# All lists of all engines in another order, in a two-layer kernel on eight cores

## The chip, the cores and the metric

The kernel runs on the 8 NeuronCores of one Trainium2 chip, each core with its own data and with no exchange between them. The metric is device time in microseconds (us) of the slowest core. Before the change three runs have a median of 306.57 us (306.46 to 307.67).

## What is computed

Input x has 4 sequences of 2048 tokens with 256 channels, in float32. Two layers follow each other.

```python
x = x + L0_attn(layernorm(x))       # linear attention, 8 heads of 32 channels, one q = k = v projection
#   feat = elu(x@Wq) + 1;  KV = feat^T (q/L);  Z = 1/(feat . Ksum + eps);  msg = (feat KV Z L) @ Wm
#   x + layernorm(msg)*g1+b1 + layernorm(relu(msg@W1)@W2)*g2+b2
x = x + L0_ffn(layernorm(x))        # routed attention, E = 8 experts, D = 128
#   logits = normalised(x) @ normalised(sim) - sigmoid(gates);  m = logits > 0 (or the best 2)
#   q, k, v = sum over experts e of m[:, e] * (x @ proj[e])
#   attn = softmax(causal(q k^T / sqrt(D))) @ v
#   final = sum over e of (m*routing)[:, e] * (attn @ o_proj[e])
```

## The kernel before

Two cores share a sequence of 16 tiles of 128 tokens: each makes keys and values for all 16 tiles, and queries and outputs for 8 of them, every other one. A pair of tiles is one of its own and one of the other core's. Products are made in three passes of high and low parts (`product`, L108), so one step `expert` is 6 matmuls, `hidden` or `message` or `mlp` 12.

Three stages follow each other, and each engine (TensorE, VectorE, ScalarE, GpSimd) runs in every stage through a list of step names written out by hand in the file. `plan` turns a list into steps and `run` issues them one after the other; a step first waits on semaphores for what it needs. The order of the lists is the whole schedule: nothing reorders at run time, and an engine that waits in one step holds up all behind it. The lists are:

- first stage (`stage1`, `*_FIRST`): layer norm statistics of x, projection to q in 8 units of two tiles (`turn`, `high`, `low`, `project_q`, `scaled_queries`), features (`negatives`, `exps`, `features`), their sums (`values_keys`), and folded weights (`fold_weights`, `fold_copy`, `fold_gw`, `fold_g`).
- second stage (`stage2`): passes over 8 pairs of tiles. Pass 0 runs `*_START`, pass 1 `*_NEXT`, passes 2 to 5 `*_PLAN`, passes 6 to 8 `*_END` (TensorE has none for 8). A word `name+k:i` in pass b is step i of `name` for pair b+k; words for pairs that don't exist are skipped. So pass b combines the experts of pair b, while pair b+2 goes through `message`, `hidden` and `mlp` and pair b+3 through `den`, `scale_features` and `f_transpose`.
- third stage (`stage3`, `*_ATTEND`): the rest of the attention scores (`score`, `exp`), turning the probabilities (`turn`), values (`value`, `keep`) and the output projection (`out`). `out:p:r` is done by VectorE, or by ScalarE and GpSimd together, by fixed tables; a word in the list of an engine that has no part in it does nothing.

The steps that the rows and the prediction touch:

- `expert:k` (TensorE) writes one of four PSUM banks, with bank k % 4 for k under 12 and banks 2 and 3 in turn from 12 on; `combine:k` (VectorE, L1399) adds it into `acc` with the mask as factor. An expert waits for the combination that last read its bank. Even k are tiles of 384 columns, odd k of 256. Expert 0 and 1 are opened by `begin:0` and `begin:1` (ScalarE, L1204), which need the mask (`router:6`), and expert 4 and 5 wait for these.
- `hidden`, `mlp` (TensorE) with `hidden_high` (L1152) and `hidden_low` (L1319) between them; `f_transpose` with `f_high` and `f_low` (L1262), for which `hidden` waits; `den:0` to `den:2` (VectorE, L1250, L1254, L1258), for which GpSimd's `scale_features` waits; `centre`, which waits for GpSimd's `add_message`.
- `qk_transpose` (TensorE, L1546 and L1547) turns keys and queries of a finished pair, `qk_high` (ScalarE, L1212, L1213) and `qk_low` (VectorE, L1405, L1407) split them. All pairs use the same PSUM bank for it, so a `qk_transpose` waits for the `qk_low` before it. `last_turn` is `qk_transpose` of pair 7, in the third stage.
- `attend:0` to `attend:8` are early scores, 0 to 3 in pass 6 and 4 to 8 in pass 7: TensorE makes them, VectorE takes the maximum (L1239 to L1245), and ScalarE the exponentials (L1142), the first of which in a slot waits for the maximum over the whole slot.
- `score:7` to `score:10` are one slot: `exp:7` to `exp:10` (L1783) wait for the maximum that VectorE makes in `score:10` (L1826). `out:1:4` waits for `exp:10`, since it reuses the banks of the scores.

Of the kernel before, what the change touches and what calls it, by code (L numbers as in the profile page):

```python
# [2065 lines left out]
```

## Time and profile before

| | us |
|---|---|
| median of three runs | 306.57 |
| the profiled execution | 308.17 |
| its span, first to last instruction, slowest core (2) | 306.6 |
| spans of the eight cores | 303.9 to 306.6 |
| TensorE busy | 286.5 (93%) |
| VectorE busy | 225.5 (74%) |
| GpSimd busy | 169.4 (55%) |
| ScalarE busy | 121.2 (40%) |

The profiled execution took 1.6 us more than the median, and 1.6 us of it lie outside the span. Engines in the rows: PE is TensorE, DVE VectorE, ACT ScalarE, POOL GpSimd, SP the queue that issues DMAs. Times count from the span's start on core 2.

### The profile page before, as it was taken

How to read it: one execution, taken by the hardware profiler on the slowest of the kernel's cores; microseconds unless marked ns; L12 is line 12 of the kernel's file. 1: busy time of each engine (PE TensorE's matmuls, PEld its weight loads, DVE VectorE, ACT ScalarE, POOL GpSimd, SP SyncE). 2: the span in 40 equal slices, each digit the busy share in tenths (PEclk: the TensorE clock that was granted, in tenths of full speed). 3: DMA queues.
4: the chain of work that ended last, by engine and by line, in shares of the span. 5: the costliest groups of instructions: out<-in, count | busy, mean ns of one | idle time of the engine just before them, and what ended most of it. 6: DMA issues, size and time to landing. Idle time of an engine off the chain costs nothing.

```text
span 306.6 us, 7361 instructions; the slowest of 8 cores (303.9 to 306.6 us)
## 1 busy us (share of the span) xinstructions
PE 286.5 (93%) x1938; PEld 267.3 (87%) x1938; DVE 225.5 (74%) x619; ACT 121.2 (40%) x282; POOL 169.4 (55%) x334
## 2 busy tenths in 40 slices
...
DMA packets 4440, 9.98 MB, mean 33 GB/s; under 512 B 688, under 2 KB 1840, under 8 KB 4272
## 3 DMA queue, kind: packets, MB, share of 16 engines
...
## 4 chain that ended last, share of the span: by engine, by line
PE 49%; DVE 19%; issue 15%; POOL 9%; ACT 5%; DVEq 1%; POOLq 1%; ACTq 0%
PE b_X L108 14%; PE b_F L108 7%; PE c_S L108 6%; DVE b_acc L1399 5%; PE a_qp L108 4%; PE c_T L1890 3%; PE a_kvp L615 3%; PE c_Y L108 2%; DVE b_bn L1274 2%; POOL x L1052 2%; POOL b_u L1048 2%; PE a_qp L657 2%; DVE x L1857 2%; POOL b_fz L1006 2%; POOL b_rstd L1036 1%
## 5 line engine op out<-in xcount | busy, mean ns | idle before, releaser
L108 PE MATMUL b_X<-w_lo,b_h2T_hi 128*128 128x384 f32 x224 | 71.5, 319 | 2.9 <-DVE b_acc L1399 2.0
L108 PE MATMUL b_X<-w_hi,b_h2T_hi 128*128 128x384 f32 x224 | 69.2, 309 | 0.0
L108 PE MATMUL b_X<-w_hi,b_h2T_lo 128*128 128x384 f32 x224 | 68.8, 307 | 0.0
L1399 DVE SCALAR_TENSOR_TENSOR b_acc<-b_X,b_mask,b_acc 128x384 f32<-128x384 f32 x112 | 57.3, 545 | 6.4 <-PE b_X L108 3.6
L108 PEld LDWEIGHTS b_X<-w_lo,b_h2T_hi 128*128 128x128 f32 x224 | 42.0, 188 | 6.4 <-issue 6.0
L108 PEld LDWEIGHTS b_X<-w_hi,b_h2T_hi 128*128 128x128 f32 x224 | 42.2, 188 | 0.1
L108 PEld LDWEIGHTS b_X<-w_hi,b_h2T_lo 128*128 128x128 f32 x224 | 42.1, 188 | 0.0
L1766 POOL TENSOR_TENSOR x<-x,c_term 128x256 f32<-128x256 f32 x24 | 17.7, 737 | 29.1 <-ACT c_term L1806 26.5
L1034 POOL TENSOR_SCALAR b_ve<-b_mv 128x2 f32<-128x2 f32 x24 | 5.4, 225 | 29.1 <-DVE b_mv L1283 28.3
L1176 ACT ACTIVATE b_u<-x,b_negmur,b_rstd 128x256 f32<-128x256 f32 x14 | 7.7, 595 | 33.4 <-POOL b_negmur L1067 33.4
L1838 DVE TENSOR_TENSOR c_pT_lo<-c_T,c_pT_hi 128x512 fp32r<-128x512 f32 (+3 forms) x24 | 13.0, 555 | 10.4 <-ACT c_pT_hi L1791 10.4
L1274 DVE BATCH_NORM_STATS2 b_bn<-b_F 128x6 f32<-128x256 f32 x32 | 12.9, 422 | 8.9 <-PE b_F L108 8.9
L1036 POOL TENSOR_TENSOR b_rstd<-b_ve,minus_half 128x2 f32<-128x2 f32 x24 | 17.3, 719 | 3.6
L1161 ACT ACTIVATE b_u<-b_F,b_negmur,b_rstd 128x256 f32<-128x256 f32 x14 | 7.1, 560 | 27.0 <-POOL b_negmur L1043 27.0
L108 PE MATMUL b_F<-fT_lo,gw_hi 128*128 128x256 f32 x56 | 15.9, 284 | 0.6 <-DVE fT_lo L491 0.6
L108 PE MATMUL b_F<-w_lo,b_hid_hi 128*128 128x256 f32 x56 | 16.1, 288 | 0.0
L1791 ACT ACTIVATE c_pT_hi<-c_T 128x512 fp32r<-128x512 f32 (+3 forms) x24 | 11.3, 491 | 11.8 <-PE c_T L1890 6.4
L108 PE MATMUL b_F<-fT_hi,gw_lo 128*128 128x256 f32 x56 | 15.8, 283 | 0.0
L108 PE MATMUL b_F<-fT_hi,gw_hi 128*128 128x256 f32 x56 | 15.8, 282 | 0.0
L108 PE MATMUL b_F<-w_hi,b_hid_hi 128*128 128x256 f32 x56 | 15.6, 279 | 0.0
L108 PE MATMUL b_F<-w_hi,b_hid_lo 128*128 128x256 f32 x56 | 15.6, 279 | 0.0
L1105 POOL TENSOR_TENSOR v_lo<-b_acc,v_hi 128x128 fp32r<-128x128 f32 x16 | 7.3, 461 | 13.2 <-ACT v_hi L1208 13.2
...
## 6 DMA issues: line engine op xcount, KB each, us to landing
...
x<-x_in SPq DMA_DIRECT2D x2, 512.0 KB, 8.0
...
wo_raw<-W SPq DMA_DIRECT2D x1, 512.0 KB, 9.2
a_w_raw<-W SPq DMA_DIRECT2D x1, 512.0 KB, 11.2
```

The lines of the kernel that those rows point to most:

```text
L108: last = eng.matmul(out, a, b, start=(begin and i == 0), stop=(end and i == n - 1))
L615: last = pe.matmul(kvp[:, half, 0:V1], feat[:, u * FIRST + i, cols], q[:, u % 4, i, half, :], start=(u == 0 and i == 0), stop=(u == UNITS ...
L1036: pool.tensor_tensor(rstd[:, n, :], ve[:, n, :], t["minus_half"][:, 0:N], ALU.pow).then_inc(steps.sem, 1)
L1105: pool.tensor_tensor(v_lo[:, tile, :], acc[:, b % 2, i, D:KV], v_hi[:, tile, :].bitcast(F32), ALU.subtract).then_inc(v_lo_ready.sem, 1)
L1161: act.activation(u[:, b % 2, i, :], msg_bank(b, i), ACT.Identity, scale=rstd[:, 0, i:i + 1], bias=negmur[:, 0, i:i + 1]).then_inc(msg_norm ...
L1176: act.activation(u[:, b % 2, i, :], x1[:, b * N + i, :], ACT.Identity, scale=rstd[:, 2, i:i + 1], bias=negmur[:, 1, i:i + 1]).then_inc(h2_ ...
L1274: dve.bn_stats(bn[:, n, i, :], src).then_inc(st_ready[n].sem, 1)
L1399: dve.scalar_tensor_tensor(out=acc[:, b % 2, i, 0:w], in0=expert_bank(k)[:, 0:w], scalar=mask[:, b % 2, i, e:e + 1], in1=acc[:, b % 2, i, ...
L1766: pool.tensor_tensor(acc, acc, term[:, p % 2, n, :], ALU.add).then_inc(added.sem, 1)
L1791: act.activation(pT_hi[:, n % 3, lo:], T[n % 3][:, lo:], ACT.Copy).then_inc(p_hi.sem, 1)
L1838: dve.tensor_tensor(pT_lo[:, n % 3, lo:], T[n % 3][:, lo:], pT_hi[:, n % 3, lo:].bitcast(F32), ALU.subtract).then_inc(p_lo.sem, 1)
L1890: last = pe.transpose(T[n % 3][:, i * P:(i + 1) * P], probs(j * TILES + i)[:, u * P:(u + 1) * P], ident[:, :])
```

## The change

It replaces the order of the words in nearly all 24 lists, of all engines and all stages. No step, tile, shape or semaphore is changed. Where lists name steps that do nothing on an engine, their place has no effect. The diff, cut to the lists and lines that are spoken of:

```diff
--- before.py
+++ after.py
...
-PE_FIRST = """turn:0 turn:1 project_q:0 turn:2 turn:3 project_q:1 turn:4 project_q:2 project_q:3 turn:5 turn:6
-    values_keys:0 project_q:4 turn:7 project_q:5 project_q:6 values_keys:1 values_keys:2 fold_weights:0
-    sim_norms turn_features project_q:7 values_keys:3 values_keys:4 values_keys:5 fold_weights:1
+PE_FIRST = """turn:0 turn:1 project_q:0 turn:2 turn:3 project_q:1 turn:4 project_q:2 turn:5 project_q:3 turn:6
+    project_q:4 turn:7 project_q:5 values_keys:0 values_keys:1 project_q:6 project_q:7 sim_norms
+    fold_weights:0 values_keys:2 values_keys:3 values_keys:4 fold_weights:1 turn_features values_keys:5
     values_keys:6 values_keys:7 fold_weights:2 turn_kv den fold_gw:0 fold_gw:1 turn_scaled key_sums fold_g"""
...
-ACT_FIRST = """wq_high high:0 high:1 high:2 scaled_queries:0 high:3 exps:0 gate_exp high:4 scaled_queries:1
...
-    exps:4 scaled_queries:5 scaled_queries:6 fold_copy:0 exps:5 base:0 scaled_queries:7 exps:6 features_turned
...
-POOL_FIRST = """row_scales:0 base_scales:0 row_scales:1 base_scales:1 row_scales:2 base_scales:2 row_scales:3
...
-    base_scales:5 base_scales:6 sim_norm bias_sum key_diagonal:0 base_scales:7 key_diagonal:1 sigmoid"""
+ACT_FIRST = """wq_high high:0 high:1 high:2 scaled_queries:0 high:3 scaled_queries:1 high:4 exps:0 high:5 high:6
...
+    fold_copy:0 exps:5 scaled_queries:6 scaled_queries:7 exps:6 gate_exp w2_high exps:7 features_turned
...
+POOL_FIRST = """row_scales:0 order_tables row_scales:1 base_scales:0 base_scales:1 row_scales:2 base_scales:2
+    row_scales:3 row_scales:4 base_scales:3 base_scales:4 row_scales:5 bias_sum row_scales:6 triangle
...
-PE_PLAN = """hidden+2:0 hidden+2:1 qk_transpose-1 expert:2 expert:3 message+2 expert:4 expert:5 h2_transpose+1
-    mlp+2:0 mlp+2:1 expert:6 expert:7 expert:8 expert:9 expert:10 expert:11 expert+1:0 expert:12
-    f_transpose+3 expert:13 expert+1:1 expert:14 expert:15"""
-PE_NEXT = """hidden+2:0 hidden+2:1 qk_transpose-1 expert:2 expert:3 expert:4 expert:5 expert:6 expert:7 message+2
-    expert:8 expert:9 mlp+2:0 mlp+2:1 expert:10 expert:11 f_transpose+3 h2_transpose+1 expert:12
-    expert:13 expert+1:0 expert:14 expert:15 expert+1:1"""
-PE_END = """attend:0 hidden+2:1 hidden+2:0 expert:2 attend:4 attend:1 attend:5 h2_transpose+1 expert:3 expert:4
-    expert:5 expert:6 f_transpose+3 expert:7 expert:8 attend:6 expert:9 expert:10 attend:7 expert:11
-    attend:2 expert+1:0 expert+1:1 message+2 expert:12 expert:13 attend:8 attend:3 mlp+2:0 mlp+2:1
-    expert:14 expert:15 qk_transpose-1"""
-DVE_START = """den+1:0 den+1:1 den+1:2 hidden_low:0 den+2:0 hidden_low:1 stats:0:0 stats:0:1 aggr:0 den+2:1 den+2:2
...
-    add:0 add:1 stats:2:0 stats:2:1 aggr:2 hidden_low+1:1 den+3:0 normal_x1 low_weights+1 low_weights+2
...
-DVE_PLAN = """qk_low-1 hidden_low+2:0 hidden_low+2:1 stats+2:0:0 combine:2 combine:3 combine:4 combine:5 stats+2:0:1 aggr+2:0
-    stats+2:1:0 h2_low+1 combine:6 stats+2:1:1 aggr+2:1 combine:7 combine:8 den+3:0 centre+2:0 den+3:1 den+3:2
-    combine:9 combine:10 combine:11 centre+2:1 add+2:0 add+2:1 stats+2:2:0 stats+2:2:1 aggr+2:2 combine:12 f_low+3
-    combine:13 logits+1 router+1:1 combine:14 router+1:2 router+1:3 router+1:4 router+1:5 router+1:6 combine:15"""
...
-DVE_END = """attend:0 add+2:1 h2_low+1 combine:2 combine:3 combine:4 combine:5 den+3:0 attend:4 attend:5 centre+2:1
...
-    router+1:2 router+1:3 aggr+2:2 router+1:4 router+1:5 router+1:6 combine:15 f_low+3 stats+2:2:0 qk_low-1"""
...
-ACT_PLAN = """qk_high-1 hidden_high+2:0 begin:0 begin:1 v_high-1:0 hidden_high+2:1 h2_high+1 normalise_message+2
-    v_high-1:1 f_high+3 normalise_x1+2 gate_exp+1 base+4"""
-ACT_NEXT = """begin:0 begin:1 v_high-1:0 v_high-1:1 hidden_high+2:0 qk_high-1 base+4 hidden_high+2:1
-    normalise_message+2 h2_high+1 f_high+3 normalise_x1+2 gate_exp+1"""
-ACT_END = """v_high-1:0 hidden_high+2:0 begin:0 h2_high+1 begin:1 attend:4 attend:0 v_high-1:1 attend:1 attend:5
-    f_high+3 attend:6 hidden_high+2:1 normalise_x1+2 attend:2 attend:3 attend:7 attend:8
-    normalise_message+2 qk_high-1 gate_exp+1"""
...
+PE_PLAN = """hidden+2:0 hidden+2:1 qk_transpose-1 expert:2 expert:3 expert:4 message+2 expert:5 mlp+2:0
+    h2_transpose+1 expert:6 mlp+2:1 expert:7 expert:8 f_transpose+3 expert:9 expert:10 expert:11
+    expert+1:0 expert:12 expert+1:1 expert:13 expert:14 expert:15"""
+PE_NEXT = """expert:2 hidden+2:0 qk_transpose-1 hidden+2:1 expert:3 expert:4 expert:5 message+2 expert:6
+    h2_transpose+1 expert:7 mlp+2:0 mlp+2:1 expert:8 expert:9 expert:10 f_transpose+3 expert:11
+    expert:12 expert+1:0 expert:13 expert+1:1 expert:14 expert:15"""
+PE_END = """f_transpose+3 attend:0 attend:4 attend:1 mlp+2:0 attend:5 expert:2 expert:3 h2_transpose+1 expert:4
+    expert:5 expert:6 expert:7 attend:6 expert:8 hidden+2:1 expert:9 attend:7 attend:2 expert:10
+    attend:8 attend:3 message+2 expert:11 expert+1:0 expert+1:1 expert:12 qk_transpose-1 hidden+2:0
+    mlp+2:1 expert:13 expert:14 expert:15"""
+DVE_START = """den+1:0 den+1:1 den+1:2 den+2:0 hidden_low:0 hidden_low:1 stats:0:0 stats:0:1 den+2:1 aggr:0
...
+    hidden_low+1:0 add:0 add:1 stats:2:0 stats:2:1 aggr:2 hidden_low+1:1 stats+1:0:0 stats+1:0:1 normal_x1
...
+    stats+2:1:0 stats+2:1:1 combine:8 combine:9 combine:10 aggr+2:1 combine:11 centre+2:0 combine:12 h2_low+1
+    add+2:0 combine:13 centre+2:1 combine:14 add+2:1 f_low+3 stats+2:2:0 stats+2:2:1 logits+1 aggr+2:2
...
+DVE_PLAN = """qk_low-1 hidden_low+2:0 hidden_low+2:1 combine:2 combine:3 stats+2:0:0 stats+2:0:1 aggr+2:0 den+3:0 den+3:1
+    combine:4 den+3:2 h2_low+1 combine:5 combine:6 stats+2:1:0 stats+2:1:1 combine:7 combine:8 aggr+2:1 combine:9
+    centre+2:0 centre+2:1 combine:10 combine:11 add+2:0 add+2:1 stats+2:2:0 stats+2:2:1 combine:12 logits+1 aggr+2:2
+    combine:13 f_low+3 router+1:1 router+1:2 router+1:3 combine:14 router+1:4 router+1:5 combine:15 router+1:6"""
...
+DVE_END = """stats+2:0:0 attend:0 stats+2:2:1 attend:4 combine:2 combine:3 hidden_low+2:0 combine:4 attend:5 attend:1
...
+    attend:2 attend:7 combine:10 attend:8 attend:3 combine:11 logits+1 router+1:1 add+2:1 den+3:0 combine:12
+    f_low+3 combine:13 den+3:1 den+3:2 router+1:2 qk_low-1 hidden_low+2:1 centre+2:1 router+1:3 combine:14
...
+ACT_START = """high_weights+1 high_weights+2 hidden_high:0 hidden_high:1 high_weights+3 f_high+1 scale_message base+1
...
+    hidden_high+2:1 normalise_message+2 normalise_x1+1 h2_high+1 f_high+3 base+4 gate_exp+1 normalise_x1+2"""
+ACT_PLAN = """qk_high-1 begin:0 v_high-1:0 hidden_high+2:0 v_high-1:1 hidden_high+2:1 begin:1 h2_high+1
+    normalise_message+2 f_high+3 base+4 gate_exp+1 normalise_x1+2"""
+ACT_NEXT = """begin:0 v_high-1:0 qk_high-1 begin:1 hidden_high+2:0 hidden_high+2:1 h2_high+1 v_high-1:1
+    normalise_message+2 f_high+3 base+4 normalise_x1+2 gate_exp+1"""
+ACT_END = """begin:0 f_high+3 v_high-1:0 begin:1 v_high-1:1 h2_high+1 attend:4 attend:0 attend:1 attend:5
+    attend:6 attend:2 hidden_high+2:0 attend:3 qk_high-1 attend:7 attend:8 hidden_high+2:1 gate_exp+1
+    normalise_message+2 normalise_x1+2"""
...
-POOL_PLAN = """message_norm+2 ksum_product+3 add_message+2 rstds+2:1 scale_features+3 v_low-1:0 x1_normal+2
-    x1_norm+2 v_low-1:1 routing+1 residual+4"""
+POOL_PLAN = """ksum_product+3 message_norm+2 scale_features+3 add_message+2 v_low-1:0 rstds+2:1 v_low-1:1
+    x1_normal+2 residual+4 routing+1 x1_norm+2"""
...
-PE_ATTEND = """last_turn turn:0:0 turn:0:1 turn:0:2 score:0 score:1 turn:0:3 value:0:0 value:0:1 turn:0:4 score:2 value:0:2
-    turn:0:5 value:0:3 turn:0:6 turn:0:7 value:0:4 score:3 value:0:5 value:0:6 value:0:7 score:4 score:5 score:6
-    out:0:0 out:0:1 out:0:2 out:0:3 score:7 out:0:4 out:0:5 score:8 out:0:6 score:9 out:0:7 score:10 out:1:0
...
+PE_ATTEND = """score:0 last_turn turn:0:0 turn:0:1 turn:0:2 score:1 score:2 turn:0:3 turn:0:4 value:0:0 value:0:1 value:0:2
+    turn:0:5 score:3 value:0:3 turn:0:6 value:0:4 turn:0:7 value:0:5 value:0:6 value:0:7 score:4 score:5 score:6
+    out:0:0 out:0:1 out:0:2 out:0:3 score:7 out:0:4 out:0:5 score:8 score:9 score:10 out:0:6 out:0:7 out:1:0
...
-DVE_ATTEND = """turn:0:0 out:3:2 out:0:1 turn:0:1 out:0:5 score:0 score:1 turn:0:2 out:0:3 turn:0:3 turn:0:4 score:2
-    turn:0:5 out:2:5 turn:0:6 turn:0:7 sums:0 score:3 keep:0 score:4 out:1:3 score:5 score:6 out:0:0
-    out:0:2 score:7 out:0:4 score:8 out:1:1 out:0:6 score:9 out:0:7 score:10 out:1:0 out:1:2 turn:1:0
...
+DVE_ATTEND = """turn:0:0 turn:0:1 score:0 turn:0:2 score:1 turn:0:3 turn:0:4 score:2 turn:0:5 out:1:3 out:0:3 sums:0
+    turn:0:6 turn:0:7 score:3 score:4 keep:0 score:5 score:6 out:0:0 out:0:2 score:7 out:0:4 out:2:5 score:8
+    score:9 score:10 out:1:5 out:0:6 out:0:5 out:0:7 out:1:0 out:1:2 out:1:4 turn:1:0 turn:1:1 turn:1:2
...
```

## Rows read from the trace of the kernel before

**Rows 1.** Waits of TensorE, whole span: total us, times, longest us.
```profile
PE b_F L1546 <- DVE qT_lo L1407: 3.0, 1, 3.0
PE b_X L108 <- DVE b_acc L1399: 2.0, 7, 0.6
PE c_S L108 <- ACT c_probs L1783: 1.9, 1, 1.9
...
PE b_F L108 <- DVE kT_lo L1319: 1.2, 1, 1.2
```

Of the windows in Rows 2 and 3 the columns are: start and end, length, busy time (and instructions) of TensorE, its weight loads, VectorE, ScalarE and GpSimd, granted clock as a share of full speed, DMA share, GB/s.

**Rows 2.** Windows cut at TensorE's steps: passes 2, 5, 6 and 7, then attention.
```profile
110.47:134.02 23.55, 23.09 (x169) 22.45 (x168) 18.43 (x61) 6.67 (x16) 15.61 (x32) 1.00 0.01 2
...
180.99:204.00 23.01, 22.37 (x165) 22.07 (x164) 16.55 (x52) 5.57 (x15) 11.40 (x27) 1.00 0.01 1
204.00:238.02 34.02, 33.98 (x219) 31.93 (x217) 27.95 (x79) 9.22 (x29) 7.42 (x21) 1.00 0.01 1
238.02:254.41 16.39, 12.92 (x70) 10.87 (x69) 9.69 (x25) 10.52 (x31) 7.15 (x8) 0.90 0.01 1
254.41:268.36 13.95, 12.01 (x48) 9.24 (x49) 11.57 (x26) 7.68 (x23) 4.43 (x6) 0.93 0.06 19
```

**Rows 3.** Windows of one granted clock each.
```profile
22.40:30.01 7.61, 7.61 (x60) 7.61 (x59) 6.22 (x17) 5.53 (x12) 6.91 (x16) 0.81 0.88 286
120.00:200.00 80.00, 78.63 (x569) 76.76 (x568) 58.98 (x176) 22.22 (x53) 47.79 (x92) 1.00 0.01 2
242.34:245.75 3.41, 3.41 (x13) 2.72 (x12) 3.02 (x7) 2.79 (x6) 1.51 (x2) 0.50 0.00 0
262.04:267.07 5.03, 4.38 (x17) 3.28 (x15) 4.37 (x10) 1.64 (x5) 0.74 (x1) 0.81 0.16 54
269.65:273.06 3.41, 3.41 (x14) 2.91 (x13) 2.33 (x5) 2.15 (x5) 1.78 (x3) 0.50 0.00 0
```

**Rows 4.** Groups by line and shape: the combinations (busy us, mean ns | idle before).
```profile
L1399 DVE SCALAR_TENSOR_TENSOR b_acc<-b_X,b_mask,b_acc 128x384 f32<-128x384 f32 x56 | 34.3, 612 | 5.8 <-PE b_X L108 3.3 <-ACT b_acc L1204 1.9
L1399 DVE SCALAR_TENSOR_TENSOR b_acc<-b_X,b_mask,b_acc 128x256 f32<-128x256 f32 x56 | 26.8, 478 | 0.6 <-PE b_X L108 0.2
```

**Rows 5.** Timeline of TensorE (start, us, what, [idle before]): stops in passes 1, 3, 5.
```profile
92.51 0.41 PE L108 MATMUL b_X<-w_lo,b_h2T_hi 128*128 128x384 f32 x1 [0.65 <-ACT b_acc L1204]
92.76 0.34 PE L108 MATMUL b_X<-w_hi,b_h2T_hi 128*128 128x384 f32 x1
92.94 0.33 PE L108 MATMUL b_X<-w_hi,b_h2T_lo 128*128 128x384 f32 x1
...
152.25 0.42 PE L108 MATMUL b_X<-w_lo,b_h2T_hi 128*128 128x384 f32 x1 [0.21 <-DVE b_acc L1399]
...
202.16 0.41 PE L108 MATMUL b_X<-w_lo,b_h2T_hi 128*128 128x384 f32 x1 [0.64 <-DVE b_acc L1399]
```

**Rows 6.** Timeline of VectorE, early in pass 3.
```profile
145.80 0.43 DVE L1274 BATCH_NORM_STATS2 b_bn<-b_F 128x6 f32<-128x256 f32 x1 [1.81 <-PE b_F L108]
```

**Rows 7.** Timelines of ScalarE and VectorE at the end of pass 7.
```profile
237.56 0.47 ACT L1142 ACTIVATE feat<-b_F,b_nmax 128x256 f32<-128x256 f32 x1 [5.77 <-DVE b_nmax L1245]
...
239.35 0.39 ACT L1212 ACTIVATE kT_hi<-b_F 128x256 fp32r<-128x256 f32 x1
...
240.01 0.42 DVE L1405 TENSOR_TENSOR kT_lo<-b_F,kT_hi 128x256 fp32r<-128x256 f32 x1 [1.57 <-ACT qT_hi L1213]
```

**Rows 8.** Timelines of VectorE and ScalarE around the last maximum.
```profile
263.14 1.07 DVE L1857 SCALAR_TENSOR_TENSOR x<-c_Y,c_weight,x 128x256 f32<-128x256 f32 x2
...
265.43 0.69 ACT L1783 ACTIVATE c_probs<-c_S,c_nmax 128x512 f32<-128x512 f32 x1 [4.11 <-DVE c_nmax L1826]
...
268.00 0.21 ACT L1783 ACTIVATION_READ_ACCUMULATOR c_probs<-c_S,c_nmax 128x1 f32 x1
```

**Rows 9.** The DMA of the vectors: its issue, and KB, us to landing.
```profile
8.06 0.56 SPq L309 DMA_DIRECT2D vectors<-norms  x1
...
vectors<-norms SPq DMA_DIRECT2D x1, 512.0 KB, 11.7
```

More of the change, by code:

```diff
@@ L724 @@
 PE_START = """hidden:0 hidden:1 message f_transpose+1 mlp:0 mlp:1 hidden+1:0 hidden+1:1 f_transpose+2 message+1
-    mlp+1:0 h2_transpose mlp+1:1 expert:0 expert:1 expert:2 hidden+2:0 hidden+2:1 expert:3 message+2
+    mlp+1:0 h2_transpose mlp+1:1 expert:0 expert:1 expert:2 expert:3 hidden+2:0 hidden+2:1 message+2
     expert:4 expert:5 expert:6 expert:7 expert:8 mlp+2:0 mlp+2:1 expert:9 expert:10 expert:11
-    f_transpose+3 h2_transpose+1 expert:12 expert:13 expert+1:0 expert+1:1 expert:14 expert:15"""
@@ L748 @@
-DVE_PLAN = """qk_low-1 hidden_low+2:0 hidden_low+2:1 stats+2:0:0 combine:2 combine:3 combine:4 combine:5 stats+2:0:1 aggr+2:0
-    stats+2:1:0 h2_low+1 combine:6 stats+2:1:1 aggr+2:1 combine:7 combine:8 den+3:0 centre+2:0 den+3:1 den+3:2
-    combine:9 combine:10 combine:11 centre+2:1 add+2:0 add+2:1 stats+2:2:0 stats+2:2:1 aggr+2:2 combine:12 f_low+3
-    combine:13 logits+1 router+1:1 combine:14 router+1:2 router+1:3 router+1:4 router+1:5 router+1:6 combine:15"""
-DVE_NEXT = """combine:2 combine:3 combine:4 qk_low-1 hidden_low+2:0 combine:5 hidden_low+2:1 stats+2:0:0
-    stats+2:0:1 aggr+2:0 den+3:0 den+3:1 den+3:2 combine:6 combine:7 combine:8 combine:9 stats+2:1:0
-    stats+2:1:1 aggr+2:1 combine:10 combine:11 centre+2:0 h2_low+1 combine:12 combine:13 add+2:0
-    centre+2:1 stats+2:2:0 add+2:1 f_low+3 stats+2:2:1 aggr+2:2 logits+1 combine:14 combine:15
-    router+1:1 router+1:2 router+1:3 router+1:4 router+1:5 router+1:6"""
@@ L757 @@
-DVE_END = """attend:0 add+2:1 h2_low+1 combine:2 combine:3 combine:4 combine:5 den+3:0 attend:4 attend:5 centre+2:1
-    add+2:0 combine:6 combine:7 hidden_low+2:0 stats+2:2:1 centre+2:0 combine:8 combine:9 combine:10 attend:1
-    stats+2:1:1 stats+2:0:0 attend:6 aggr+2:0 aggr+2:1 stats+2:0:1 combine:11 logits+1 attend:2 den+3:1
-    combine:12 stats+2:1:0 den+3:2 hidden_low+2:1 attend:7 combine:13 attend:8 attend:3 combine:14 router+1:1
-    router+1:2 router+1:3 aggr+2:2 router+1:4 router+1:5 router+1:6 combine:15 f_low+3 stats+2:2:0 qk_low-1"""
@@ new lines @@
+DVE_PLAN = """qk_low-1 hidden_low+2:0 hidden_low+2:1 combine:2 combine:3 stats+2:0:0 stats+2:0:1 aggr+2:0 den+3:0 den+3:1
+    combine:4 den+3:2 h2_low+1 combine:5 combine:6 stats+2:1:0 stats+2:1:1 combine:7 combine:8 aggr+2:1 combine:9
+    centre+2:0 centre+2:1 combine:10 combine:11 add+2:0 add+2:1 stats+2:2:0 stats+2:2:1 combine:12 logits+1 aggr+2:2
+    combine:13 f_low+3 router+1:1 router+1:2 router+1:3 combine:14 router+1:4 router+1:5 combine:15 router+1:6"""
+DVE_NEXT = """combine:2 qk_low-1 hidden_low+2:0 hidden_low+2:1 combine:3 combine:4 combine:5 combine:6 stats+2:0:0
+    combine:7 stats+2:0:1 aggr+2:0 h2_low+1 den+3:0 stats+2:1:0 den+3:1 den+3:2 stats+2:1:1 aggr+2:1
+    combine:8 combine:9 combine:10 combine:11 f_low+3 combine:12 centre+2:0 centre+2:1 add+2:0
+    combine:13 add+2:1 stats+2:2:0 stats+2:2:1 aggr+2:2 combine:14 logits+1 combine:15 router+1:1
+    router+1:2 router+1:3 router+1:4 router+1:5 router+1:6"""
```

77 lines of the change are left out of this document (38 added, 39 removed).

## The prediction

> **What bounds the kernel now.** I read the page first: TensorE is busy 93% of the span, VectorE 74%, so an order can win only what TensorE loses. Next TensorE's waits [rows 1]: the two longest are single events of 3.0 and 1.9 us, both in the attention stage; the seven behind the combination of experts (L1399) are about 0.25 each. Then the span cut at the first TensorE step of each pass [rows 2]. The reader is to see that passes 2 to 5, the steady ones, last 23.0 (pass 5) to 23.6 us (pass 2; 3 and 4 alike) with 0.5 to 0.6 us of idle TensorE each, while the two stretches that begin at 238.02 and 254.41 hold 3.5 and 1.9 us of idle time, in 16.4 and 14.0 us. Last the granted clock in short windows [rows 3]: after each of the two long waits TensorE runs 3.41 us at 0.50 of full speed, which is 1.2 instead of 2.4 GHz, from 242.34 and from 269.65. Each such stretch does 1.7 us of work in 3.41 and so costs 1.7 us more. The second price of a long wait nearly equals the first.
>
> **How a list is weighed.** Engines run their lists in order, so for each new list I laid the steps end to end with durations of the trace, and looked up for every wait who gives it and when. A combination costs VectorE 0.53 us for the 384-column tile and 0.39 for the 256-column one: 0.61 and 0.48 less the 0.08 by which neighbours overlap [rows 4]. Matmuls of 384 columns start 0.18 us apart but last 0.34 [rows 5], so a TensorE stop also loses the 0.16 us of overlap. A semaphore takes some 0.15 us from VectorE to TensorE.
>
> **Passes 2 to 5 (PE_PLAN, DVE_PLAN).** VectorE idles early in the pass, 1.8 us of it in one wait for the second MLP matmul group [rows 6], and is packed solid over the last 13 us, where TensorE stops twice for a combination (0.21 us at 152.25 and the other alike; once, 0.64, in pass 5) [rows 5]. The change moves `den+3` (a 512-column sum, an addition, a reciprocal, some 1.0 us with their waits) from the packed part into the idle one, and on TensorE spreads the two MLP groups between experts. Laid end to end from T = start of `hidden+2:0`: TensorE needs 12.4 us for experts 2 to 15, 1.8 for the next pair's first two, 2.8 for hidden, 2.8 for MLP, 1.4 for message, 1.2 for transposes, 22.5 in all. Expert 14 is reached at 20.7 and its bank is free at 20.1; expert 15 at 21.7, free at 21.7; the next `hidden` at 22.5 with `f_low+3` done at 22.2; the next `qk_transpose` at 25.3 with combine:15 done at 24.9. ScalarE has `begin:0` done at T + 4.4, two steps before expert 4 needs it. GpSimd's `x1_norm+2`, now last, ends 8 us into the next pass; there `den+3` starts at 8.8, so this hides too, with no slack. The two stops go: 0.46 (pass 2, 23.55 less 23.09 busy, [rows 2]) + 2 x 0.16 = 0.78 us a pass, 0.80 in pass 5 (one stop of 0.64). 3 x 0.78 + 0.80 = 3.1; I take **2.7**, since four of these margins are under 0.3 us.
>
> **Pass 1 (PE_NEXT).** TensorE waits 0.65 us for ScalarE's `begin:0` ahead of expert 4 (92.51 in [rows 5]). In the new order `begin:0` is ScalarE's first step, but behind `normalise_x1+2`, now the last step of START, which ends near 91.4; expert 4 still waits some 0.4 and expert 5 some 0.2 for `begin:1`. With one stop fewer later, **0.4**.
>
> **Passes 6 and 7, and the seam to the attention stage.** Now `qk_transpose@6` is TensorE's last step, and ScalarE's copy of it (L1212) stands behind the exponentials of attend:6 to 8, which wait for the maximum until 237.56 [rows 7]. So the copy runs at 239.35, VectorE's low part at 240.01, and `last_turn` starts at 240.99 after 2.97 us. In PE_END after, three experts (2.5 us) come behind `qk_transpose`, and in ACT_END its copy stands ahead of attend:7 and 8; PE_ATTEND begins with score:0 (0.7 us) ahead of `last_turn`. Laid end to end from 204.00: the maximum at +29.6, exponential 6 until +30.4, the copy until +31.1, the low part +32.2, expert 15 until +32.7, score:0 until +33.4, combine:15 at +33.4, `last_turn` at +33.6. TensorE then stops 0.2 instead of 2.97. The passes 6 and 7 themselves stay at 34.0 [rows 2]: my 32.7 leaves out many pauses too short for a row, and VectorE gives its combinations as late as before. In the first half of attention (to out:0:0, now 16.39 us, [rows 2]) TensorE's work is 10.6 us at full speed. With short stops only, I take the clock not to fall; but then VectorE sets the pace: score:2 and the low parts behind it hold up values 5 and 6 by 0.4 and 0.3, keep:0 holds up out:0:0 by 0.5. End to end 12.3 us, 4.1 less; I take **3.7**.
>
> **From out:0:0 to out:1:4.** out:1:4 writes a bank that the last exponential must have read. VectorE makes the last maximum at 265.3, and the four exponentials take 2.8 us [rows 8] while TensorE has nothing to do. The change puts scores 8, 9 and 10 ahead of out:0:6 and out:0:7 on both engines. VectorE saves the two outs, 2.0 us, ahead of that maximum; score:10 is then bound by exponential 6 and TensorE has those two outs as cover. out:1:2 and out:1:3 now wait 0 to 0.3 us for VectorE to read their banks. Laid out: 11.5 us against 13.95. That takes full speed, and 262 to 267 ran at 0.81 [rows 3], so **2.0**. With no long wait the 3.41 us at half speed behind it go: **1.7**. From there to the end the order is the same in effect (out:1:5 to 1:7 sit earlier; 0.7 us at 288.4 for keep:1 stays, as VectorE still has out:1:7 ahead of it), no gain.
>
> **The first 87 us.** Same matmuls; TensorE is packed from 10.5 on and stays so by my count. What could show: ScalarE's `fold_copy:0` now waits behind all projections for `fold_weights:0` (29.0), with exps 5 to 7 and two scaled queries behind it; they finish at 34 to 35 and `values_keys:7` wants them at 35.5. `bias_sum` moves ahead of row_scales 6, but the vectors have landed at 19.8 [rows 9], and it runs after 22. In START the 1.2 us wait [rows 1] stays, since `hidden_low+1:1` still stands behind `aggr:2`; `h2_transpose+1` comes 0.4 sooner than its input, and `centre+2:0` blocks VectorE for 0.9 us. Between a gain of 0.5 and a loss of 2 I take a loss of **0.9**.
>
> **Sum.** 2.7 + 0.4 + 3.7 + 2.0 + 1.7 - 0.9 = 9.6 us. The profiled execution took 308.17 us, span 306.6 and 1.6 around it, 1.6 above the median of 306.57; seen from it 298.6, from the median **297.0**.
>
> **A rule against this change.** For 80 us in the middle TensorE is 98% busy and the clock stays at 1.00; 0.81 is granted at 22.4 to 30.0, with DMA at 0.88, and at 262 to 267 [rows 3]. The Trainium skill's page "TensorE: Matmul & The Clock Gate" (Seeing it yourself) says that a peak-current limit takes a whole die to 13/16 once a third core runs dense matmuls, and holds it under load. By that rule the 80 us would already stand at 0.81; the trace disagrees.
>
> **Rivals.**
> (a) The half-speed stretches stay, or VectorE becomes the bound of the first half of attention and puts new waits of 1 to 2 us there. For it: VectorE's margins in score:2, keep:0 and the early outs are nil. Against: waits of 1.2 us elsewhere [rows 1] drew no half speed. Gives back 1.7 to 5: 298.7 to 302. Chance 0.24.
> (b) The packed part of DVE_PLAN slips past the margins and each steady pass waits as before, and the new first stage loses 2 to 3 us behind `fold_copy:0`: 297.0 + 2.7 + 2.5 = 302.2, 300.5 to 304.9. Chance 0.10.
> (c) The effects cancel, or the lists' waits meet at the same points: within 0.5% (the least that a measurement of this kernel can tell from no change), 305.0 to 308.1. Chance 0.05.
> (d) Slower: a denser TensorE draws the 0.81 clock through the middle. Each us of matmul work then costs 0.23 more (1 / 0.81 - 1). To pass 308.1 it must eat 11.1 us, so it decides from 48 us of work newly at 0.81; over 80 us it costs 18, giving 315. For it: the two stretches on record. Against: 80 us at 98% busy and full clock. Chance 0.05, and 0.01 for slower in other ways.
> The forecast itself, 294 to 299.5, has 0.55.
>
> **Range.** The costs taken between bounds add up to 1.5 us below (3.1, 4.1, 0.5 for the head) and the rivals (a) and most of (b) lie above: 293.5 to 303.5. Faster by over 0.5%: 0.55 + 0.24 + 0.10 = 0.89; within: 0.05; slower: 0.06.
>
> **What would show it.** Passes 2 to 5 at 22.7 to 22.9 us with no TensorE wait on L1399 over 0.1; `last_turn` within 0.5 us of its predecessor; out:1:4 waiting under 0.6; no window at 0.50 between 230 and 290. I am wrong if TensorE shows a wait over 1 us at any seam, if a half-speed stretch stays in attention, or if the first 87 us grow by over 2 us.

## The result, and the profile after

The changed kernel took 294.81 us (median) against 306.7 for the kernel before, a ratio of 0.960 (95% interval 0.958 to 0.963): 11.9 us faster, where 9.6 were forecast (297.0). On a second chip the ratio was 0.961 (0.958 to 0.963). One of its four executions took 325.71 us with two cores at a mean granted clock of 0.816, which is what rival (d) describes, as did four of the 42 later executions of it and its variants and none of the 46 of the kernel before; the ratios leave such executions out, and what draws them is not shown. Its profiled execution took 294.69 us, with a span of 293.1, 13.5 below the 306.6 of before. The eight spans lie close together:

```profile
core 0: 293.1 us, clock 0.996
...
core 3: 293.1 us, clock 0.996
core 4: 293.0 us, clock 0.999
...
core 7: 292.2 us, clock 0.999
```

TensorE's waits, which answer to [rows 1] (total us, times, longest us). Then the windows that answer to [rows 2], cut at the same steps (pass 1, passes 2 to 5, passes 6 and 7, end of pass 7 to out:0:0, from there to out:1:4), the first two of [rows 3], and one over the whole attention stage:

```profile
PE b_F L1546 <- DVE b_acc L1399: 1.3, 2, 0.7
PE b_F L108 <- DVE kT_lo L1319: 1.3, 1, 1.3
PE c_S L108 <- DVE c_oT_lo L1844: 0.7, 1, 0.7
...
PE c_Y L108 <- DVE c_pT_lo L1838: 0.4, 1, 0.4
```

```profile
85.17:107.86 22.69, 22.69 (x169) 22.44 (x168) 17.60 (x56) 7.17 (x17) 16.99 (x32) 1.00 0.01 1
107.86:130.39 22.53, 22.53 (x170) 22.34 (x168) 18.81 (x60) 7.22 (x17) 15.36 (x31) 1.00 0.01 2
130.39:153.79 23.40, 22.73 (x170) 22.36 (x168) 18.82 (x54) 7.21 (x17) 14.39 (x29) 1.00 0.01 1
153.79:177.18 23.39, 22.72 (x169) 22.36 (x168) 18.82 (x54) 6.18 (x15) 14.42 (x29) 1.00 0.01 1
177.18:199.27 22.09, 22.09 (x165) 21.93 (x164) 16.95 (x53) 5.63 (x14) 10.88 (x26) 1.00 0.01 2
199.27:232.47 33.20, 33.20 (x220) 32.21 (x219) 27.92 (x77) 11.54 (x35) 7.67 (x23) 1.00 0.01 2
232.47:244.64 12.17, 11.35 (x69) 9.22 (x68) 9.43 (x24) 8.99 (x23) 4.29 (x6) 1.00 0.00 1
244.64:256.71 12.07, 11.55 (x49) 8.95 (x49) 10.05 (x23) 8.30 (x24) 7.40 (x10) 1.00 0.00 1
...
22.40:30.01 7.61, 7.61 (x69) 7.61 (x69) 5.22 (x16) 5.48 (x13) 6.80 (x17) 1.00 0.73 215
120.00:200.00 80.00, 78.66 (x577) 77.53 (x576) 64.39 (x189) 20.99 (x50) 45.92 (x92) 1.00 0.01 2
230.00:290.00 60.00, 55.50 (x330) 47.27 (x328) 44.50 (x97) 34.26 (x87) 26.05 (x34) 1.00 0.04 15
```

The reader is to see three things. The 3.0 and 1.9 us waits and the two windows at 0.50 behind them are gone. Pass 1, passes 2 and 5, and passes 6 and 7 have no idle TensorE left. And two waits are new: L1546 for L1399, 0.67 us each, one in pass 3 (23.40 long, 22.73 busy), one in pass 4.

Set against the forecast, us, each stretch from TensorE step to TensorE step. TensorE multiplies ones from 1.4 us on; what is called the first matmul, here and below, is its first on x (L593):

| stretch | before | after | difference | forecast |
|---|---|---|---|---|
| to the first matmul on x | 8.08 | 8.32 | +0.24 | |
| first stage, to hidden:0 | 35.49 | 34.37 | -1.12 | |
| START | 43.17 | 42.48 | -0.69 | +0.9 for these three |
| pass 1 | 23.73 | 22.69 | -1.04 | -0.4 |
| passes 2 to 5 | 93.53 | 91.41 | -2.12 | -2.7 |
| passes 6 and 7 | 34.02 | 33.20 | -0.82 | 0 |
| to out:0:0 | 16.39 | 12.17 | -4.22 | -3.7 |
| to out:1:4 | 13.95 | 12.07 | -1.88 | -2.0 |
| to the last matmul | 32.91 | 31.08 | -1.83 | -1.7 |

With the tail (5.33 and 5.31) these differences are the 13.5 us of the spans.

### The profile page after: what moved, and what is told of

Same layout as the page of the kernel before. It is cut to its first block, busy times and chain, and to the rows that moved or that the text cites. A ratio compares the mean times of both kernels' runs of the same rounds, so it can differ in the third digit from the quotient of the medians.

```text
span 293.1 us, 7361 instructions; the slowest of 8 cores (292.2 to 293.1 us)
## 1 busy us (share of the span) xinstructions
PE 278.8 (95%) x1938; PEld 263.0 (90%) x1938; DVE 227.5 (78%) x619; ACT 122.1 (42%) x282; POOL 169.7 (58%) x334
## 4 chain that ended last, share of the span: by engine, by line
PE 76%; DVE 11%; issue 7%; POOL 3%; ACT 1%; DVEq 1%; POOLq 0%; ACTq 0%
PE b_X L108 32%; PE b_F L108 14%; PE c_S L108 5%; PE a_qp L108 4%; DVE x L1857 2%; PE c_T L1890 2%; PE c_Y L108 2%; PE a_kvp L615 2%; PE a_qp L657 2%; PE b_X L1513 2%; DVE c_cmax L1821 2%; PE b_X L1515 1%; PE b_X L1514 1%; POOL x L1766 1%; PE a_misc L650 1%
## 5 line engine op out<-in xcount | busy, mean ns | idle before, releaser
L1399 DVE SCALAR_TENSOR_TENSOR b_acc<-b_X,b_mask,b_acc 128x384 f32<-128x384 f32 x112 | 59.2, 546 | 10.4 <-PE b_X L108 8.0
L1193 ACT ACTIVATE b_expo<-b_gated 128x16 f32<-128x16 f32 x8 | 1.7, 218 | 45.9 <-DVE b_gated L1378 45.9
L1036 POOL TENSOR_TENSOR b_rstd<-b_ve,minus_half 128x2 f32<-128x2 f32 x24 | 17.6, 735 | 3.6
L1105 POOL TENSOR_TENSOR v_lo<-b_acc,v_hi 128x128 fp32r<-128x128 f32 x16 | 7.5, 476 | 12.0 <-ACT v_hi L1208 11.9
```

What stands on the lines that cost most here:

```text
L1036: pool.tensor_tensor(rstd[:, n, :], ve[:, n, :], t["minus_half"][:, 0:N], ALU.pow).then_inc(steps.sem, 1)
L1105: pool.tensor_tensor(v_lo[:, tile, :], acc[:, b % 2, i, D:KV], v_hi[:, tile, :].bitcast(F32), ALU.subtract).then_inc(v_lo_ready.sem, 1)
L1399: dve.scalar_tensor_tensor(out=acc[:, b % 2, i, 0:w], in0=expert_bank(k)[:, 0:w], scalar=mask[:, b % 2, i, e:e + 1], in1=acc[:, b % 2, i, ...
```

## What the traces say before any experiment

**The new waits.** VectorE and GpSimd of the changed kernel at the end of pass 2, and TensorE in pass 3 (start, us, what):

```profile
131.13 1.29 DVE L1370 TENSOR_TENSOR beaten<-b_above 128x128 f32<-128x128 f32 x1 [0.31 <-issue]
132.34 0.61 DVE L1399 SCALAR_TENSOR_TENSOR b_acc<-b_X,b_mask,b_acc 128x384 f32<-128x384 f32 x1
...
130.88 1.29 POOL L1024 TENSOR_TENSOR x<-x,b 128x512 f32<-128x512 f32 x1
...
134.09 0.41 PE L1546 MATMUL b_F<-ident,b_acc 128*128 128x128 f32 x2 [0.67 <-DVE b_acc L1399]
```

L1370 is `router:3`, a small subtraction. Over the eight passes (min/median/max ns) it is, before and then after:

```profile
L1370 DVE TENSOR_TENSOR beaten<-b_above x8: 390/403/419, 66.4 to 222.1; 128x128 f32<-128x128 f32 x8
```

```profile
L1370 DVE TENSOR_TENSOR beaten<-b_above x8: 398/410/1299, 64.6 to 216.1; 128x128 f32<-128x128 f32 x8
```

In passes 2 and 3 it takes 1.30 us. It begins 0.25 us into GpSimd's `residual+4` (L1024) and ends 0.25 us after it, as if it had run only once GpSimd was through. In pass 4, which has no `residual+4`, it takes 0.41 again and no wait follows. The change had moved `residual+4` from the end of POOL_PLAN to ahead of `routing+1`; combines 14 and 15 behind L1370 slide by 0.9 us, and TensorE waits.

**The 0.81 clock.** In the two profiled executions it was on cores 0 to 3 of before alone. The same window on core 5 of the same execution:

```profile
22.40:30.01 7.61, 7.61 (x69) 7.61 (x68) 6.22 (x17) 5.55 (x13) 6.91 (x17) 1.00 0.68 192
```

There the old first stage lasts 34.11 us, not 35.49. So 1.4 us of the 13.5 belong to that one execution and not to the change, whose first stage is 0.25 us longer.

## The experiments

Stretches of TensorE in each run's profiled execution, us, on the slowest core (where cores differ, a second one). `first` is from the first matmul on x to hidden:0, `out00` from the end of pass 7 to out:0:0, `out14` from there to out:1:4, `rest` to the end of the last matmul:

```
                first START  p1    p2    p3    p4    p5    p6+7  out00 out14 rest  ratio
before, core 5  34.11 43.15 23.67 23.56 23.51 23.51 22.98 34.02 16.12 13.90 32.76
changed         34.37 42.48 22.69 22.53 23.40 23.39 22.09 33.20 12.17 12.06 31.09 0.960
e5 changed      34.38 42.49 22.74 22.53 23.40 23.40 22.10 33.22 12.17 12.02 31.07 0.961
e1              34.37 42.49 22.67 22.85 22.78 22.53 22.10 33.20 12.17 12.05 31.11 0.955
e6              34.36 42.49 22.69 22.53 22.78 22.62 22.10 33.19 12.16 12.04 31.09 0.955
e7              34.35 42.46 22.69 22.53 22.85 22.63 22.10 33.19 12.18 12.05 31.09 0.956
e10             34.35 42.48 22.67 22.53 22.71 22.64 22.10 33.20 12.19 12.01 31.11 0.954
e12, core 3     34.12 42.51 22.69 22.53 22.69 22.65 22.11 33.19 12.17 12.01 31.11 0.954
e2 PLAN         34.12 43.13 23.69 22.52 23.39 23.40 22.10 34.14 16.41 13.94 32.95 0.990
e3 END, ATTEND  34.10 43.18 23.35 23.54 23.50 23.45 23.00 33.97 12.19 12.02 31.08 0.973
e4 head lists   34.44 42.55 22.69 23.39 23.49 23.53 22.97 34.05 17.65 13.90 32.89 0.994
   its core 1   34.36 42.48 22.67 23.36 23.53 23.51 22.99 33.99 16.43 13.88 32.85
e11 PLAN,END,A. 34.10 43.13 23.69 22.53 23.40 23.40 22.12 33.21 12.17 12.05 31.22 0.963
e8              34.35 42.53 22.66 22.53 23.38 23.40 22.10 33.19 12.14 14.28 32.80 0.973
e9, core 7      34.38 42.51 22.69 22.53 23.39 23.40 22.10 35.29 16.12 11.99 31.07 0.975
   its core 2   34.38 42.49 22.76 22.53 23.40 23.39 22.10 35.25 14.54 11.99 31.08
```

Ratios are to runs of the kernel before on the same chip, with 95% intervals of 0.001 to 0.003 to either side. Two entries need a word. Core 2 of e4 has 17.65 because its clock stood at 0.50 for 6.83 us (236.56 to 243.39), twice as long as on core 1. Pass 1 of e3, whose lists are those of before, has 23.35 because TensorE waits 0.30 us there for `begin:0`; on core 1 of e3 it waits 0.66, as in before.

### e1: the addition moved away from router:3

```diff
-POOL_PLAN: ... rstds+2:1 v_low-1:1 x1_normal+2 residual+4 routing+1 x1_norm+2
+POOL_PLAN: ... rstds+2:1 v_low-1:1 residual+4 x1_normal+2 routing+1 x1_norm+2
```

> The changed kernel with one step moved: GpSimd's residual+4 (L1024, a 128x512 addition of 1.29 us) stands ahead of x1_normal+2 in POOL_PLAN, where GpSimd idled 3.9 us, instead of behind it. Theory P (shared port): in passes 2 and 3 of the changed kernel the 128x128 subtraction of router:3 (L1370) took 1.30 us instead of 0.41, because it started 0.25 us into that addition and ended with it; combines 14 and 15 slid by 0.9 and TensorE waited 0.67 us for them at qk_transpose. Then L1370 is 0.41 in all passes, the two TensorE waits on L1399 at 134 and 157 go, passes 3 and 4 last 22.5 us instead of 23.4, and the kernel is 1.5 to 1.7 us faster than the changed one (293.1 to 293.3, ratio to before 0.956). Rival V (VectorE is simply full and its passes cannot be shorter than 23.4): L1370 may shorten, but the wait stays at another combination and the time stays at 294.8 within 0.3.

Ratio 0.9545 (0.9525 to 0.9565), some 1.8 us faster than the changed kernel by the ratios, 1.1 by the spans. L1370 is 0.41 us in all passes and both waits are gone, which refutes that VectorE was simply full. But passes 2 and 3 lasted 22.85 and 22.78. The collision had moved:

```profile
125.71 1.54 DVE L1313 SCALAR_TENSOR_TENSOR x<-b_u,b_rstd,x 128x256 f32<-128x256 f32 x2
...
125.28 1.29 POOL L1024 TENSOR_TENSOR x<-x,b 128x512 f32<-128x512 f32 x1
```

The first of the two L1313, `add:0`, took 1.14 instead of 0.48 us and ended 0.28 us after L1024.

### e6 and e7: the addition late in the list

```diff
-POOL_PLAN: ... x1_normal+2 residual+4 routing+1 x1_norm+2
+e6:        ... x1_normal+2 routing+1 x1_norm+2 residual+4
+e7:        ... x1_normal+2 routing+1 residual+4 x1_norm+2
```

> The changed kernel with residual+4 as the last step of POOL_PLAN, behind x1_norm+2. With residual+4 ahead of x1_normal+2 the 1.3 us addition met another operation of VectorE with two inputs in SBUF (L1313, 1.14 instead of 0.48 us), and passes 2 and 3 lasted 22.85 instead of 22.5. At the end of the list it lies at about 139 to 140.5 (pass 3), beside qk_low, hidden_low and combine:2 to 4, which read one input from PSUM. Theory P: no instruction of VectorE on L1370 or L1313 is over 0.7 us there, passes 2 to 5 last 22.5, 22.5 to 22.7, 22.5 to 22.7 and 22.1, 1.3 to 1.7 us faster than the changed kernel. Rival Q: den+3:0, which waits for ksum_product+3 behind it (140.6), slides by 1.3 us on VectorE and with it the combinations; VectorE has 1.3 us of idle time up to expert 12 to take that in, and if it doesn't, a wait on L1399 stays at 0.3 to 0.7 and the gain is under 0.8.

> The changed kernel with residual+4 between routing+1 and x1_norm+2 in POOL_PLAN: at 136.6 to 137.9 in pass 3, beside hidden_low:0 and hidden_low:1 (one input from PSUM). Theory P: no slow L1370 or L1313, as at the end of the list. x1_norm+2 then ends 1.3 us later as well. If both late places give the same time, the late den+3:0 is the only price; if this one is slower by 0.3 or more, x1_norm has a reader that waits. Gain over the changed kernel 0.8 to 1.7 us.

Ratios 0.9551 (0.953 to 0.9571) and 0.9555 (0.9533 to 0.9577). Neither has a slow L1370 or L1313, passes 2 to 5 sum to 90.0 and 90.1 us instead of 91.4: the rise of L1370 from 0.41 to 1.30 was the cause of the two waits. Rival Q holds too, at a small price, on VectorE and GpSimd of e6:

```profile
141.07 0.69 DVE L1250 TENSOR_REDUCE b_dens<-b_fz 128x16 f32<-128x512 f32 x1 [1.56 <-POOL b_fz L1006]
...
138.44 1.28 POOL L1024 TENSOR_TENSOR x<-x,b 128x512 f32<-128x512 f32 x1
139.69 1.28 POOL L1006 TENSOR_TENSOR b_fz<-feat,ksum 128x512 f32<-128x512 f32 x1
```

`den+3:0` stands 1.56 us, and passes 3 and 4 keep 0.25 and 0.1 us of it. The place of x1_norm costs nothing that the times show, since e6 and e7 give the same.

### e5: the changed kernel beside them

> The changed kernel itself, on the same chip as the two runs beside it, as their yardstick. Of its half-speed stretches none lies before the last 10 us, so its times should lie within 0.5 us of each other while those of before spread over 1.5 us or more: ratio 0.958 to 0.962. Whether the 0.81 clock at 22 to 30 us belongs to the old order of the first stage or to one execution: it should be absent here, as it was in all four mixed kernels.

Ratio 0.9605 (0.9581 to 0.9629). Every stretch lies within 0.05 us of the first trace, and in the profiled execution nothing ran at 0.81.

### e10 and e12: versions that beat both

```diff
 DVE_PLAN (with e6's POOL_PLAN)
-  ... aggr+2:0 den+3:0 den+3:1 combine:4 den+3:2 h2_low+1 combine:5 combine:6 ...
+  ... aggr+2:0 combine:4 den+3:0 den+3:1 combine:5 den+3:2 h2_low+1 combine:6 ...
```

> The changed kernel with residual+4 last in POOL_PLAN, and in DVE_PLAN combine:4 ahead of den+3:0 and combine:5 ahead of den+3:2. With residual+4 last, passes 3 and 4 still took 22.8 and 22.65 us, since den+3:0 waited 1.56 us for ksum_product+3 with combine:4 and 5 idle behind it. Theory P: one combination (0.53 us) goes into that wait, passes 2 to 5 last 22.5, 22.5, 22.5, 22.1: 0.4 us faster than with residual+4 last alone, 1.7 faster than the changed kernel, ratio to before 0.953 to 0.956. Rival: centre+2:0, which waits 0.5 us for GpSimd's add_message+2, takes it back and passes 3 and 4 stay at 22.65 to 22.8.

Ratio 0.9535 (0.952 to 0.9549). Pass 3 came from 22.78 to 22.71, pass 4 stayed: 0.1 us, not 0.4. `den+3:0` still waits 1.04 us. The rival was nearer, though what holds the last 0.15 us of each pass I have not isolated.

e12 is e10 with the four FIRST lists of before.

> The kernel of e10 with the four FIRST lists of the kernel before. On cores without the 0.81 clock the old first stage takes 34.12 us from the first matmul to hidden:0@0, the new one 34.37. Theory A: this keeps the 34.12, START stays at 42.5 (its gain is its own lists'), and the kernel is 0.2 to 0.3 us faster than e10: ratio to before 0.952 to 0.9535. Rival: the new first stage hands VectorE or GpSimd over earlier, START goes back towards 43.15, and the kernel is 0.3 to 0.4 slower than e10, ratio 0.9545 to 0.956.

Its trace shows theory A's steps (first stage 34.12, START 42.51, so START's gain is its own lists'). The ratio, 0.9538 (0.9515 to 0.956), can't tell 0.25 us from nothing.

### e2, e3, e4 and e11: one part of the change at a time

Each is the kernel before with some of the twenty-four lists replaced by the new ones: the four PLAN lists (e2); END and ATTEND (e3); FIRST, START and NEXT (e4); PLAN, END and ATTEND (e11).

> The kernel before with the four PLAN lists of the change alone (passes 2 to 5). By the two traces these passes went from 93.5 to 91.4 us, so theory A (the stages add up): 2.1 us faster, 304.4 to 304.8, ratio 0.993. L1370 at 1.30 us in two passes and TensorE's two waits of 0.67 must show here too. The two half-speed stretches in the attention stage stay as before. Rival B (what a stage wins is lost where the old lists take over, since VectorE hands its lateness on): under 1 us.

> The kernel before with the END and ATTEND lists of the change alone (passes 6 and 7 and the attention stage). Theory A: passes 6 and 7 33.2 instead of 34.0 us, end of pass 7 to out:0:0 12.2 instead of 16.4, from there to out:1:4 12.1 instead of 13.95, the rest 31.1 instead of 32.9: 8.7 us faster, 297.6 to 298.2, ratio 0.972, no granted clock of 0.50 before the last 10 us on any core, no TensorE wait over 0.7 after 110. Of it 1.7 to 3.4 us are the two half-speed stretches. The 0.81 clock at 22 to 30 us on cores 0 to 3, if it comes from the order of the first stage, must be there, as its lists are the old ones. Rival: the half-speed stretches come from how dense the stage is and not from the long stops, and at least one stays: 300 to 301.

> The kernel before with the FIRST, START and NEXT lists of the change alone (first stage, start, pass 1). By the traces these stretches went from 35.5 + 43.2 + 23.7 to 34.4 + 42.5 + 22.7 us. Theory A (all of it is the order): 2.8 us faster, 303.7 to 304.0, ratio 0.991, and no 0.81 clock at 22 to 30 on any core. Rival C (1.4 us of it is only that the profiled execution of before drew the 0.81 clock there on cores 0 to 3, whatever the lists): 1.3 to 1.8 us faster, 305.0, and 0.81 may show here or not. My own first estimate of a loss of 0.9 us here would give 307.

> The kernel before with the PLAN, END and ATTEND lists of the change (all but the first stage, START and pass 1). With END and ATTEND alone passes 6 and 7 took 34.0 us as before, with PLAN alone 34.15, in the changed kernel 33.2. Theory H (handing over): the new END list gains its 0.8 us only when pass 5 ends with VectorE on time, which is what the PLAN lists do; then passes 6 and 7 take 33.2 here, and this kernel lies at the changed one plus what the head is worth: by the step table 0.65 + 1.0 - 0.25 = 1.4 to 1.6 us, 296.1 to 296.9. Rival: passes 6 and 7 stay at 34.0 (the first stage's lists matter for them), 297.0 to 297.7.

e3: 0.9733 (0.9706 to 0.976), 8.2 us of gain against 8.7 expected, and no stretch at half speed before the end on any core, with the old passes 1 to 5 untouched: a denser middle of the kernel is not needed to keep the clock up. e4: 0.9935 (0.9915 to 0.9954), 2.0 us, nearer to rival C than to A; 0.25 lost in the first stage, 0.65 won in START, 1.0 in pass 1 and 0.2 in pass 2. No 0.81 in its profiled execution, nor in those of e2, e3, e11 and e12, which have the old FIRST lists: the order of the first stage doesn't draw it by itself.

Passes 6 and 7 take 33.97 us with the new END lists alone, because pass 6 begins with a wait for VectorE's last combination of pass 5 (TensorE of e3), and 33.21 in e11 (window of passes 6 and 7), where the new PLAN lists end pass 5 on time. Theory H held:

```profile
205.68 0.35 PE L108 MATMUL b_X<-w_lo,b_h2T_hi 128*128 128x256 f32 x1 [0.53 <-DVE b_acc L1399]
```

```profile
200.52:233.73 33.21, 33.21 (x220) 32.21 (x219) 27.92 (x77) 11.53 (x35) 7.65 (x23) 1.00 0.01 2
```

e11's ratio is 0.9632 (0.9618 to 0.9646), 296.16 us, as expected.

e2 shows the two long L1370 and the two waits of 0.67 as well, and passes 6 and 7 gave back 0.1. Its ratio is 0.9902 (0.9885 to 0.9919), 3.0 us where I expected 2.1, and passes 2 to 5 do give 2.1. The rest fits the half-speed stretches. In 11 executions of before, the 88 cores fall into groups by mean clock: 32 cores at 0.993 or more, mean span 302.5; 36 at 0.983 to 0.988, 304.7; 20 at 0.978 or 0.979, 306.0. The traces say what a group is: core 0 of e2 (0.993) has one stretch of 3.41 us at 0.50 ahead of its last matmul, core 5 of before (0.987) two, and core 7 of before (0.979) one of 6.83 us, from 238.32 on, and one of 3.41. The slowest core sets the time, and in 8 of the 11 at least one core was in the last group. Of e2's 48 cores none was. Why not, no run shows.

### e8: the late stop brought back

```diff
-PE_ATTEND:  ... score:8 score:9 score:10 out:0:6 out:0:7 out:1:0 ...
+PE_ATTEND:  ... score:8 out:0:6 score:9 out:0:7 score:10 out:1:0 ...
-DVE_ATTEND: ... score:8 score:9 score:10 out:1:5 out:0:6 out:0:5 out:0:7 out:1:0 ...
+DVE_ATTEND: ... score:8 out:0:6 score:9 out:0:7 score:10 out:1:5 out:0:5 out:1:0 ...
```

> The changed kernel with scores 9 and 10 back behind out:0:6 and out:0:7 on TensorE and on VectorE. Theory S: the last exponential comes about 1.9 us later, out:1:4 stops TensorE for 1.5 to 2.0 us again, and one stretch of 3.41 us at half speed follows it on all cores, worth another 1.7: 3.3 to 3.8 us slower than the changed kernel, 298.2 to 298.8. Rival: the stop alone comes back, full clock stays (its 1.9 us are not long enough by themselves, the lower density before it was needed): 1.5 to 2.0 slower, 296.4 to 296.9.

Ratio 0.9728 (0.9705 to 0.9751), 3.8 us slower than e5. On TensorE (its wait, then the window from 0.7 us behind it):

```profile
258.61 0.47 PE L108 MATMUL c_S<-c_wo_lo,c_oT_hi 128*128 128x512 f32 x1 [2.69 <-ACT c_probs L1784]
```

```profile
259.33:262.75 3.42, 3.42 (x14) 2.96 (x14) 1.13 (x3) 1.45 (x5) 2.62 (x4) 0.50 0.00 0
```

The stop gave 2.3 us (12.02 to 14.28), the half speed behind it 1.7 (31.07 to 32.80), on all eight cores. Theory S held; the wait was longer than the 1.5 to 2.0 I named.

### e9: the cover of the seam taken away

```diff
-PE_END:    ... expert:12 qk_transpose-1 hidden+2:0 mlp+2:1 expert:13 expert:14 expert:15
+PE_END:    ... expert:12 hidden+2:0 mlp+2:1 expert:13 expert:14 expert:15 qk_transpose-1
-PE_ATTEND: score:0 last_turn ...
+PE_ATTEND: last_turn score:0 ...
```

> The changed kernel with qk_transpose-1 back at the end of PE_END and last_turn ahead of score:0, the other engines' lists untouched: the cover of the seam (three experts of 2.6 us and score:0) taken away on TensorE alone. Theory S: ScalarE's copy and VectorE's low part, 0.55 + 0.65 us and three hand-overs, lie bare, and attend:7 and attend:8 wait behind the copy: last_turn starts 1.5 to 2.7 us after its predecessor, and a stretch at half speed follows on at least some cores; 2 to 4.5 us slower than the changed kernel, 297.0 to 299.5. It also shows how long a stop has to be here: the stops of 1.94 us and more drew half speed on all or most cores, the waits of 1.36 us and less on none. Rival: VectorE has enough to do there (combines 14 and 15), so the stop is under 1 us, full clock stays and the loss is under 1 us.

Ratio 0.9746 (0.9732 to 0.976), 4.3 us slower than e5. `last_turn` stops 2.44 us; pass 6, which uses the same list, loses another 2.1, which I had left out. TensorE of core 7, then 3.41 us of core 7 and of core 2 from 0.70 us behind the stop on each (on core 2 it ends at 237.08):

```profile
235.76 0.41 PE L1546 MATMUL b_F<-ident,b_acc 128*128 128x128 f32 x2 [2.44 <-DVE b_acc L1399]
```

```profile
236.46:239.87 3.41, 3.41 (x15) 3.10 (x14) 1.31 (x3) 1.67 (x4) 0.19 (x1) 0.50 0.00 0
...
237.78:241.19 3.41, 3.41 (x24) 2.95 (x23) 2.18 (x5) 2.73 (x7) 0.18 (x1) 1.00 0.00 0
```

In the same time core 2 issues 24 matmuls and core 7 issues 15. The stop is the same on all cores, but cores 0, 1 and 7 fell to half speed and five did not. The stretch to out:0:0 is 16.12 us against 14.54: the half speed costs 1.6, the stop by itself 2.4. The three had their first matmul on x at 6.8 to 7.2 us, the five at 8.0 to 8.5.

## Why the prediction was right, and where it was not

**Right.** The bound (TensorE's losses, not its work), both long waits and their causes, and that the clock's share ends with them. To out:0:0 I laid 12.3 us end to end; it took 12.17, with the small waits in the places named: 0.44 at a value, 0.27 at out:0:0. I had taken 0.4 off for safety. out:1:4 came after 12.07 (laid 11.5, taken 11.95), and from there on 1.83 us went, where I had put 1.7 for the half-speed stretch. VectorE's idle 1.81 us ahead of the second MLP group's statistics [rows 6] is down to 0.15, with `den+3` ahead of it. `last_turn` starts 0.11 us behind score:0, where I had laid 0.2, and ScalarE's copy of qk_transpose [rows 7] runs ahead of the exponentials of attend:7 and 8, at 229.96. e9 and e8 show both mechanisms by taking their cover away. Rival (a) did not come: the longest wait in attention is 0.68, and 230 to 290 us shows a clock of 1.00. By the peak-current rule of the Trainium skill's page "TensorE: Matmul & The Clock Gate" (Seeing it yourself) a denser TensorE should have met the 0.81 clock, rival (d). In the profiled execution 120 to 200 us shows 78.66 us busy at 1.00, so this trace disagrees again.

**Passes 2 to 5: the margin at qk_transpose.** Passes 2 and 5 are as laid, 22.53 and 22.09, better than my 22.7 to 22.9. Passes 3 and 4 are 0.8 longer. The step that failed put combine:15 at 24.9 us after T, the start of `hidden+2:0`, with router:3 at its old 0.40 us; it was done at 26.1 (133.94 against T = 107.86), and 0.9 of these 1.2 us are L1370. I had weighed GpSimd's new list only by who waits for its results; what it does beside a VectorE instruction, I left out. "No TensorE wait on L1399 over 0.1" was wrong by two waits of 0.67, and e1, e6 and e7 show why.

**Passes 6 and 7: "VectorE gives its combinations as late as before".** It doesn't: 33.20, not 34.0. The lateness was inherited from pass 5, as e3 and e11 show. I did not carry my own gain in passes 2 to 5 over into the next stretch.

**Pass 1: the end of START.** I put normalise_x1+2's end near 91.4 and so left 0.4 and 0.2 us of waits. It ended at 89.66, with begin:0 done at 90.12 ahead of expert 4 at 90.27. The whole stop of 0.65 went, and 0.15 later on with it.

**The first 87 us: +0.9 was of the wrong sign.** The new first stage costs 0.25 us (34.12 to 34.37), and START, which I gave no gain, wins 0.65: its stops of 0.19 and 0.25 (ahead of message:2 and expert:10) are gone. The other 1.4 us were the 0.81 clock of the profiled execution.

**The sum.** The terms erred by 3.9 us against the profiled spans. Of that 1.4 was no part of the change, and the forecast from the median erred by 2.2. All large misses but the one in passes 2 to 5, where I had 0.6 too much, were on the same side. The range was summed wrongly too: its own bounds (3.1, 4.1 and a gain of 0.5 for the head) lie 0.4, 0.4 and 1.4 from what I took, which is 2.2 and not 1.5, so by them the least time was 294.8, just what was measured. The kernel before also has one to three half-speed lengths of 3.41 us on each of eight cores and is timed by the slowest of them; the changed kernel has none until its last matmul is over.
